# Output rows scattered inside the last expert loop, row turning moved into it, and normalisation of two earlier layers spread over two engines

## What was changed

Layer 0: each router weight goes along with its token's row; rows carry half the token, and the evacuation of a block adds the half token to its weighted result (doubling it on the way into the experts), so that after the loop one addition of the two loaded arrays gives residual plus results. Layers 0 and 1: the normalisation takes a square root on ScalarE and a reciprocal on VectorE, and its scaling and shift of the five tiles runs on ScalarE. Layer 3: the mixer's normalisation writes the contiguous `xc` itself, with no copy afterwards; rows carry their token's number and their slot, TensorE turns four blocks' rows ahead of the loop and twelve inside its first four blocks, each block's results are scattered by GpSimd to `outputs` in the loop, and two loads bring them back, in place of the store to `yrows` and the 20 gathers.

```diff
                 v.wait_ge(xc_ready, n)
                 v.wait_ge(rstd_ready, n)
                 for k in range(KD):
-                    if layer in (0, 2):
+                    if layer in (0, 2, 6):
                         ins = v.tensor_tensor(xc[:, k, sl], xc[:, k, sl], rs[:, sl], ALU.mult)
                     else:
                         ins = v.tensor_tensor(hgroup(k, g), compact(xc[:, k, sl]), compact(rs[:, sl]), ALU.mult)
...
                 a.wait_ge(r_x_ready, i + 1)
-                a.activation(x1[0:n, i, :], PS[0:n, i % 7, 0:D], ACT.Copy).then_inc(r_x_evac, 1)
+                a.activation(x1[0:n, i, :], PS[0:n, i % 7, 0:D], ACT.Identity, bias=zcol[0:n, 0:1],
+                             scale=0.5).then_inc(r_x_evac, 1)
...
-            for h in range(2):
-                cols = c1[:, 3 * h + 2, 0:len(HALVES[h])]
-                a.wait_ge(router_dve, ROUTE["spread%d" % h])
-                act_then(a.activation(cols, cols, ACT.Ln, scale=1.0 / D, bias=epscol[:, 0:1]))
-                a.activation(cols, cols, ACT.Exp, scale=-0.5).then_inc(router_act, 1)
+            for h, tiles in enumerate(HALVES):
+                scale_rows_act(h, tiles, y1[0], c1, ROUTE)
...
+        def scale_rows_act(h, tiles, X, c, route):
+
+            a = nc.scalar
+            lo, m = tiles[0][0], len(tiles)
+            shift, spread = [c[:, 3 * h + x, 0:m] for x in (0, 2)]
+            a.wait_ge(router_dve, route["spread%d" % h])
+            a.activation(spread, spread, ACT.Sqrt, scale=1.0 / D, bias=epscol[:, 0:1]).then_inc(router_act, 1)
+            a.wait_ge(router_dve, route["scale%d" % h])
+            for i, n in tiles:
+                ins = a.activation(X[:, i, :], X[:, i, :], ACT.Identity, bias=shift[:, i - lo:i - lo + 1],
+                                   scale=spread[:, i - lo:i - lo + 1])
+            ins.then_inc(router_act, 1)
+
+        def row_statistics_dve(h, tiles, X, bn, c, route):
+
+            v = nc.vector
+            lo, m = tiles[0][0], len(tiles)
+            for i, n in tiles:
+                ins = v.bn_stats(bn[:, i, :], X[:, i, :])
+            dve_then(ins)
+            even, odd = [bn[:, lo:lo + m, 3 * x:3 * x + 3] for x in range(2)]
+            apart, mean, spread = [c[:, 3 * h + x, 0:m] for x in range(3)]
+            v.tensor_tensor(apart, even[:, :, 1], odd[:, :, 1], ALU.subtract)
+            v.tensor_tensor(mean, even[:, :, 1], odd[:, :, 1], ALU.add)
+            dve_then(v.tensor_tensor(spread, even[:, :, 2], odd[:, :, 2], ALU.add))
+            dve_then(v.tensor_tensor(apart, apart, apart, ALU.mult))
+            v.scalar_tensor_tensor(out=spread, in0=apart, scalar=D / 4.0, in1=spread, op0=ALU.mult,
+                                   op1=ALU.add).then_inc(router_dve, 1)
+            v.wait_ge(router_act, route["root%d" % h])
+            dve_then(v.reciprocal(spread, spread))
+            v.scalar_tensor_tensor(out=apart, in0=mean, scalar=-0.5, in1=spread, op0=ALU.mult,
+                                   op1=ALU.mult).then_inc(router_dve, 1)
...
-                v.tensor_reduce(wt1[:, k, :], gt1, AX, ALU.add)
+                v.tensor_reduce(X1[:, :, D + 2 + k], gt1, AX, ALU.add)
...
+                        second, w0, w1 = to1[:, 0, lo:hi], xb1[:, lo:hi, D + 2], xb1[:, lo:hi, D + 3]
+                        v.scalar_tensor_tensor(out=ws1[:, 0, lo:hi], in0=second, scalar=0.0, in1=w0, op0=ALU.is_equal,
+                                               op1=ALU.mult)
+                        dve_then(v.tensor_tensor(ws1[:, 1, lo:hi], second, w1, ALU.mult))
+                        dve_then(v.tensor_tensor(ws1[:, 0, lo:hi], ws1[:, 0, lo:hi], ws1[:, 1, lo:hi], ALU.add))
...
-                v.tensor_copy(xt1[:, b % 2].rearrange("q k n -> q (k n)"), PS[:, 6 + b % 2, 0:D]).then_inc(ex_x_ready, 1)
+                v.tensor_scalar(xt1[:, b % 2].rearrange("q k n -> q (k n)"), PS[:, 6 + b % 2, 0:D], 2.0, None,
+                                ALU.mult).then_inc(ex_x_ready, 1)
...
-                v.tensor_copy(ye1[:, b % 2, :], PS[:, 5, 0:D]).then_inc(ex_out, 1)
+                v.scalar_tensor_tensor(out=ye1[:, b % 2, :], in0=PS[:, 5, 0:D], scalar=ws1[:, 0, b:b + 1],
+                                       in1=xb1[:, b, 0:D], op0=ALU.mult, op1=ALU.add).then_inc(ex_out, 1)
...
             for h, tiles in enumerate(HALVES):
-                normalize_rows(h, tiles, x1, bn1, c1, outputs_loaded(h, 0), y1, wt1, ROUTE["scale%d" % h])
+                lo, m = tiles[0][0], len(tiles)
+                v.wait_ge(*outputs_loaded(h, 0))
+                dve_then(v.tensor_tensor(y1[0][:, lo:lo + m], y1[0][:, lo:lo + m], y1[1][:, lo:lo + m], ALU.add))
+                row_statistics_dve(h, tiles, y1[0], bn1, c1, ROUTE)
...
                 if b:
                     first(b - 1)
             first(NB3 - 1)
-            for h in range(2):
-                cols = rc3[:, 3 * h + 2, 0:len(HALVES[h])]
-                a.wait_ge(router_dve, ROUTE3["spread%d" % h])
-                act_then(a.activation(cols, cols, ACT.Ln, scale=1.0 / D, bias=epscol[:, 0:1]))
-                a.activation(cols, cols, ACT.Exp, scale=-0.5).then_inc(router_act, 1)
+            for h, tiles in enumerate(HALVES):
+                scale_rows_act(h, tiles, x3, rc3, ROUTE3)
             a.wait_ge(router_pe, ROUTE3["turned_back"])
             for x in range(2):
                 a.activation(hP[:, 0, x * NP:(x + 1) * NP, 0:T], compact(turned_tokens(0)[:, x * NP * T:(x + 1) * NP * T]),
             v.wait_ge(rows_scattered, 2 * 16 * 2 * NTL)
             dve_then(v.tensor_tensor(x3, x3, S3, ALU.add))
             for h, tiles in enumerate(HALVES):
-                normalize_rows(h, tiles, x3, bn3, rc3, outputs_loaded(h, 1), y3, None, ROUTE3["scale%d" % h])
+                lo, m = tiles[0][0], len(tiles)
+                v.wait_ge(*outputs_loaded(h, 1))
+                for k in range(2):
+                    dve_then(v.tensor_tensor(x3[:, lo:lo + m], x3[:, lo:lo + m], y3[k][:, lo:lo + m], ALU.add))
+                row_statistics_dve(h, tiles, x3, bn3, rc3, ROUTE3)
             v.wait_ge(router_pe, ROUTE3["turned_back"])
             for x in range(2):
...
         ex_up7 = w7(UPW)
         r7 = carve(arena, AR)
-        X = r7(NTL * D).rearrange("q (i n) -> q i n", i=NTL)
+        W7 = D + 2
+        XW = r7(NTL * W7).rearrange("q (i n) -> q i n", i=NTL)
+        X = XW[:, :, 0:D]
...
         nz = aT[:, :, :, :].rearrange("q k a t -> q (k a t)")[:, 0:KD * NT].rearrange("q (k n) -> q k n", k=KD)
         o2 = overlay()
-        xg = o2(NPAIR * D).rearrange("q (j n) -> q j n", j=NPAIR)
+        xg = o2(NPAIR * W7).rearrange("q (j n) -> q j n", j=NPAIR)
+        to7 = o2(2 * NPAIR).rearrange("q (x b) -> q x b", x=2)
...
 
             return not isinstance(J, int) or J >= n
 
+        TURN_BANK = (4, 5, 2, 3, 5, 4, 5, 1)
+        TURNED_AT = ((2, 3), (4,), (5,), (6, 7))
...
-
-            def store_rows(J):
-
-                sp.wait_ge(ex_out, NBA + J + 1)
-                sp.dma_start(inp["yrows"][J * P:(J + 1) * P, :], ye[:, J % 2, :]).then_inc(ye_stored[J % 2], 16)
...
             for J in range(NPAIR):
                 if J + DEEP < NPAIR:
                     pair_up(J + DEEP)
-                if J:
-                    if J - 1 + DEEP < NPAIR:
-                        pair_down(J - 1 + DEEP)
-                    store_rows(J - 1)
-            store_rows(NPAIR - 1)
+                if J and J - 1 + DEEP < NPAIR:
+                    pair_down(J - 1 + DEEP)
+            load_outputs(y_rows, NBA + NPAIR)
             for h, tiles in enumerate(HALVES):
                 sp.wait_ge(router_dve, ROUTER["out%d" % h])
...
 
-            for x in range(NPAIR // 2):
+            def turn_rows(x, bank):
+
                 if x % 2 == 0:
                     pe.wait_ge(xg_loaded[x // 2], 48)
                 for j in range(2):
                     for k in range(KD):
-                        mm = pe.transpose(PS[:, x, (2 * j + k) * P:(2 * j + k + 1) * P], xg[:, 2 * x + j, k * P:(k + 1) * P],
-                                          ident)
+                        mm = pe.transpose(PS[:, bank, (2 * j + k) * P:(2 * j + k + 1) * P],
+                                          xg[:, 2 * x + j, k * P:(k + 1) * P], ident)
                 mm.then_inc(xe_ready, 1)
-            pe.wait_ge(xe_act, NPAIR // 4)
-            pe.wait_ge(xe_dve, NPAIR // 4)
+
+            pe.wait_ge(router_dve, ROUTER["indices"])
+            turn_rows(0, TURN_BANK[0])
+            turn_rows(1, TURN_BANK[1])
...
                     if late(J, 2):
 
                         pe.wait_ge(ex_hid, NBA + J - 1)
+                    first = isinstance(J, int)
+                    if first and J == 1:
+                        pe.wait_ge(xe_act, 2)
+                        pe.wait_ge(xe_dve, 2)
                     up(z, 0, J, i)
+                    if first and J == 1:
+                        pe.wait_ge(xe_act, 1)
+                    if first and J == 2:
```

(139 more changed lines are left out.)

## The program it belongs to

```python
# layer 0: 8 experts, top 2
logits = flat @ Wr;  w = softmax(top2(logits))
out = sum over the token's 2 experts e of  w_e * (silu(x @ Wg[e]) * (x @ Wu[e])) @ Wd[e]
# layer 1: 4 groups of 4 experts; top 2 groups, top 4 experts inside them, plus a shared expert
out = sum over 4 experts of  w_e * expert_e(x)  +  shared(x)
# layer 3: 32 experts, top 2, at most 46 tokens of each; an adapter for each pair of experts
ri = concat([x, stats(x)]);  probs = softmax(gelu(ri @ r1.T + b) @ r2.T)
out = sum over kept experts of  w * (silu(gate) * up) @ w_down[e]  +  0.05 * w * adapter_{e//2}(x)
def _layernorm(x, axis=-1, eps=1e-05):
    m = jnp.mean(x, axis=axis, keepdims=True)
    v = jnp.var(x, axis=axis, keepdims=True)
    return (x - m) / jnp.sqrt(v + eps)
```

## Baseline

| | |
|---|---|
| median of 3 executions (lowest to highest) | 1603.97 us (1602.58 to 1606.99) |
| profiled execution, its own time | 1604.57 us |
| span of the profile | 1602.8 us |
| TensorE busy | 1236.6 us (77%) |
| VectorE busy | 769.5 us (48%) |
| ScalarE busy | 436.6 us (27%) |
| GpSimd busy | 349.3 us (22%) |
| chain that ended last: TensorE, VectorE, ScalarE, GpSimd, DMA | 59%, 19%, 4%, 6%, 4% |
| bytes moved, mean | 185.63 MB, 116 GB/s |

### Its profile

The page is one execution under the profiler, slowest core; times in us unless marked ns, Lnnn a source line. Parts: engine busy times, 40 slices in busy tenths (PEclk is TensorE's granted clock), DMA queues, the critical chain, the costliest instruction groups (busy, mean ns, idle before and its releaser), DMA issues.

```text
span 1602.8 us, 27908 instructions
## 1 busy us (share of the span) xinstructions
PE 1236.6 (77%) x11404; PEld 960.4 (60%) x11404; DVE 769.5 (48%) x1442; ACT 436.6 (27%) x773; POOL 349.3 (22%) x684
## 2 busy tenths in 40 slices
PE   7997199957888993798878897798899965139970
PEld 5776199945678993555556565576777754025440
DVE  2874122234353444326666674523879767601114
ACT  0433011113521221534343433312333332011111
POOL 2000411110031111425566663100000000131004
PEclk9997599977989997778999998899999986569995
DMA  9100878840056884000000000102000023039951
GB/s 384 40 2 1 294 250 308 302 139 1 20 213 220 307 310 170 4 1 1 1 2 1 1 3 1 57 0 89 2 2 2 2 90 151 32 111 413 420 237 47
DMA packets 45844, 185.63 MB, mean 116 GB/s; under 512 B 6289, under 2 KB 23343, under 8 KB 33818
## 3 DMA queue, kind: packets, MB, share of 16 engines
q1 hardware_dynamic: 39706, 172.48, 28.8%
q0 software_dynamic: 6016, 11.43, 2.0%
HBM read 161.60 MB, written 27.08 MB: 118 GB/s over the span
## 4 chain that ended last, share of the span: by engine, by line
PE 59%; DVE 19%; issue 7%; POOL 6%; ACT 4%; DMA 4%; SPq 1%; POOLq 0%; DVEq 0%; ACTq 0%
PE PS L1121 6%; PE PS L1700 5%; PE PS L851 3%; PE PS L1133 3%; PE PS L2838 3%; PE PS L1711 2%; DVE arena L691 2%; PE PS L308 2%; PE PS L837 2%; PE PS L506 2%; DVE acc L2490 2%; PE PS L2009 1%; PE PS L2130 1%; PE PS L2878 1%; PE PS L2141 1%
## 5 line engine op out<-in xcount | busy, mean ns | idle before, releaser
L1064 POOL DMA_INDIRECT outputs<-arena x48 | 48.5, 1010 | 243.9 <-DVE arena L1299 125.0
L2960 POOL DMA_INDIRECT rows<-arena x20 | 19.4, 968 | 363.6 <-DVE arena L3093 357.8
L2086 PE MATMUL PS<-acc,arena 121*64 121x127 f32 x512 | 39.4, 303 | 30.5 <-DVE acc L2490 30.5
L1172 ACT ACTIVATE arena<-PS 128x512 f32<-128x512 f32 x26 | 15.5, 597 | 161.9 <-PE PS L1121 161.9
L851 PE MATMUL PS<-hP,ring 128*128 128x296 f32 x192 | 54.7, 430 | 5.6 <-DVE hP L244 5.6
L1121 PE MATMUL PS<-arena,ring 128*128 128x128 f32 x448 | 57.1, 284 | 0.7 <-DVE arena L1287 0.7
L608 ACT ACTIVATE arena<-PS 128x592 f32<-128x592 f32 x48 | 31.8, 664 | 92.0 <-PE PS L542 91.9
L530 PE MATMUL PS<-arena 128*37 128x296 f32 x384 | 56.9, 419 | 0.0
L1121 PEld LDWEIGHTS PS<-arena,ring 128*128 128x128 f32 x448 | 55.8, 200 | 1.7 <-issue 1.0
L691 DVE RECIPROCAL arena<-PS 128x148 f32<-128x148 f32 x48 | 51.8, 1078 | 10.1 <-PE PS L564 9.9
L2086 PEld LDWEIGHTS PS<-acc,arena 121*64 121x64 f32 x512 | 32.0, 152 | 37.8 <-issue 24.0
(11 more groups left out here) (516 smaller groups left out, 3143.4 us busy)
## 6 DMA issues: line engine op xcount, KB each, us to landing
ring<-in_ffn SPq DMA_DIRECT2D x24, 1536.0 KB, 8.2
wA<-in_ffn SPq DMA_DIRECT2D x12, 1536.0 KB, 9.0
spare<-in_ffn SPq DMA_DIRECT2D x12, 1536.0 KB, 8.4
ring<-in_experts SPq DMA_DIRECT2D x8, 1024.0 KB, 8.4
wA<-in_experts SPq DMA_DIRECT2D x8, 1024.0 KB, 12.5
hP<-in_experts SPq DMA_DIRECT2D x16, 512.0 KB, 14.6
ring<-in_experts SPq DMA_DIRECT2D x8, 512.0 KB, 10.1
arena<-in_experts SPq DMA_DIRECT2D x4, 1024.0 KB, 10.5
```

What stands on the lines that cost most here:

```text
L1064: po.indirect_dma_start(inp["outputs"], bass.IndirectOffsetOnAxis(ap=to[:, b:b + 1], axis=0), ye[:, b % 2, :], None, bounds_check=2 * NT - ...
L2086: mm = pe.matmul(PS[half(e), 2 + i, (h // 2) * NR:(h // 2 + 1) * NR], gs_L[0:NJ, p % 2, i, h * M:(h + 1) * M], gs_A[0:NJ, i, h % 4, h // 4 ...
```

## Timing with the edit

The kernel now needs 1.7% less time.

The changed kernel took 1576.61 us (median of 4 executions, 1575.66 to 1577.79) against 1603.94 us before: ratio 0.9827, 95% interval 0.9810 to 0.9844, so 1.7% faster, clear of the noise. Measured again later, it took 1573.93 us (5 executions, 1573.09 to 1579.49), ratio 0.9828 (0.9808 to 0.9848). The profiled execution took 1577.35 us, its span is 1575.5 us, 27.3 us less than before.

What follows compares the result with a forecast made beforehand. Three chains set the end: serial normalisations after layers 0 and 1's expert loops, and layer 3's loop with the gather behind it. Savings 9 + 4 + 11.4 + 1 + 2 = 27.4 us give 1576.5 us, range 1569 to 1584.

Steps and rivals of the forecast that it cites:

- the way back of layer 3's results: Layer 3's end, last evacuation to second half's data: scatters in the loop replace 20 gathers, 31.56 becomes 20.1, minus 11.4 us.
- Layer 0's end: Loaded outputs to last turning in layer 0: one addition, no exponential, scaling on ScalarE; 20.67 becomes 11.5 us, minus 9.
- Layer 1's end: Normalisation after layer 1's expert loop, which keeps its additions: 18.37 us becomes about 14.5, minus 4.
- Layer 3's start: Ahead of layer 3's loop: copies to contiguous form go, minus 2 us; longer index work costs 1.
- The loop: Layer 3's expert loop: transposes cost 4.3 us inside; earlier start and stores out of the weight queue leave about minus 2.
- The rival: Layer 3's loop: scatters compete with weight loads, land beyond about 15 us; 2.7 us per block makes 1612 us; slower 0.02.

Runs made afterwards that it cites:

- a delayed form of the kernel: The changed kernel with four idle VectorE additions of 1280 columns behind layer 0's real ones, nothing else altered: 1581.51 us, ratio 0.9874 to the kernel before.

## Looking back

### Why the prediction was right

The prediction was 1576.5 us, measured were 1576.61 us. Its terms, one by one, with what the profiles show of the two kernels and of the changed kernel with single parts put back. A half is five of the ten row tiles, which are normalised one half after the other:

- **The main cause, the way back of layer 3's results: 11.4 us predicted, 11.09 measured.** Before, 20 gathers issued one by one by GpSimd put 31.56 us between the last evacuation and the second half's data. With each block scattered inside the loop, only one scatter and the loads remain (10.12 us), but the first half's normalisation (10.35 us) is no longer hidden: 20.47 us. With stores and gathers alone put back, the changed kernel took 1587.88 us, 11.3 us more, and this stage 31.38 us. The prediction took the 9.82 us of the same sequence in layer 0 and the 10.3 us of a half there as its price, and both held to 0.3 us.
- **Layer 0's end: 9 us predicted, 8.57 measured.** Two causes. One addition of 1.50 us in place of two weighted passes of 2.08 us in each half gives 5.4 us: with rows that carry whole tokens again and the weighted passes behind the loop, the stage took 17.46 us instead of 12.10. The whole kernel took only 1.1 to 3.7 us more then (1577.67 us), layers 2 and 3, which that does not touch, having been 3.4 us shorter in its profile. The other 3.2 us come from root and scaling: with the logarithm, the exponential and VectorE's scaling put back it took 15.32 us. The mis-sized part is ScalarE's last scaling, put at 1.9 us and measured at 2.57 us for five tiles that overlap in part; one tile of 128x256 with a scale and a shift for each row takes 585 ns there. The Trainium skill, in "ScalarE: Activation LUTs", section "What ACT_TABLE_LOAD costs", gives 186 ns plus 0.833 ns an element plus about 93 ns for each such operand, 585 ns for this shape as an estimate; the trace agrees. VectorE needs only 0.41 us for such a tile, so ScalarE is the slower engine here, and 2.9 of the 3.2 us are gained in the first half: its table load (1.28 us) and its scaling (1.71 us) leave the chain, while ScalarE works beside VectorE's addition and statistics of the second half. In the second half the table load goes too, but the slower scaling takes most of that back.
- **Layer 1's end: 4 us predicted, 3.23 measured**, for the same reason, 2.57 us of scaling where 1.9 were assumed. With root and scaling put back it took 18.37 us, as before.
- **Layer 3's start: 1 us predicted, 1.42 measured.** The copies (1.88 us) went, but only 1.0 us of them came off, since TensorE's turning and router products then set the pace; the longer index work costs 0.97 us. What made up for it was not foreseen: one group of eight router products took 2.87 us where it took 4.09, with a granted clock of 0.76 instead of 0.53 (between TensorE's levels of 1.2 and 2.4 GHz; before, nearly all of it at the lower). In the turning and products that end about 2.8 us ahead of it TensorE was busy for 14.9 of 15.4 us instead of 12.5 of 16.5; that this kept the clock up is not shown. No run undid this part alone.
- **The loop: 2 us predicted, 2.9 measured, as 5.41 us of earlier start less 2.52 us of longer loop.** Here the sum hid two things that the prediction had not seen. Turning fewer rows ahead leaves TensorE's clock low (0.61 granted, between its levels of 1.2 and 2.4 GHz, after 41 us of waiting for rows) when the first experts come, and their first 16 products take 5.58 us instead of 3.65. With all rows turned ahead the loop started 5.04 us later and was 4.35 us shorter, 1575.25 us in all: the turning inside the loop, which the change is partly named for, is worth nothing that the times can show. The rest of the gain goes with the stores, which no longer delay evacuations (2.2 us of TensorE's waits before); with stores and gathers put back the loop was 1.26 us longer.
- **The rival did not happen.** The way to a slower kernel was that scatters land too late on full DMA queues, over 15 us after their issue; a delay of 2.3 us in each of 13 blocks was to eat the gain (by the prediction's own sum 2.1 us would). They landed in 5.7 us (median, at most 6.8), with the queues at 417 GB/s, and no evacuation waited for one; the stores, issued in the queue of the weights, had taken 11.7 us. The Trainium skill, in "DMA: Bandwidth & Descriptors", section "SWDGE vs HWDGE vs iDMA", says that the transfers that GpSimd and SyncE issue feed different queues inside each DMA engine, which serves them in turn; the trace agrees, in that the scatters did not stand behind the megabytes of weights.

The predicted terms add up to 27.4 us, the measured stages to 27.3. The mechanisms held and the sizes were near, but that the totals agree to 0.1 us is luck: the ends of layers 0, 1 and 3 gave 1.5 us less than predicted, layer 3's start and loop 1.3 us more and in part for reasons not foreseen, and single executions of the changed kernel spread over 6 us (its second median was 1573.93 us).

### What to carry to other kernels

When results of a loop must be brought into another order, do it inside the loop, block by block, on an engine that has time there: what is left behind it is one block and one load, not a chain of issues; count what this exposes, here a half's normalisation that the gathers had hidden. Where a reduction, a root and a scaling follow each other on one engine for two halves, give the scaling to a second engine even if it is slower, and fold factors that differ by row into the evacuations of the loop before it. Work moved from a wait into a loop where its engine is always busy gained nothing here, and lost what that work had done for the clock.

### What the runs showed of the hardware that was not expected

- TensorE busy for 9.99 of 10 us in layer 2, after 30 us at a granted clock of 1.00, had a clock of 0.53 in one profile and, some us later in the execution, 0.83 over 9.63 busy us in the profile of a delayed form of the kernel, with the same instructions (it was running products over 32 rows before it fell). Of the eight profiles, the three in which it fell there had reached layer 2 at 636.6, 636.7 and 648.4 us, the five in which it did not between 638.3 and 645.7 us; whether the moment decides is not shown. The same work around it took 30.14 us with the fall and 26.43 us without. Layers 2 and 3 up to the last mixer's normalisation took 655.1 to 656.1 us in three of the seven profiles of the changed kernel and its altered forms and 651.5 to 652.3 us in the other four, which differ as much as the smaller parts of the change; the fall stands in two of the three, so it is not the only thing that makes such a difference. Totals of kernels that differ by 5 us elsewhere can hide it: whole tokens in layer 0 cost 5.4 us where they act and 1.1 to 3.7 us in the medians.
- GpSimd's scatters of 128 rows, issued beside weight loads at 417 GB/s, landed in 5.7 us, a store of the same size behind those loads in 11.7 us.
